# Two cross-attentions and two routed feed-forward layers on one core: exponent scores in pairs, attention outputs in halves, five spread transfers, new orders

**Profiler page.** The page is one execution under the profiler, slowest core; times in us unless marked ns, Lnnn a source line. Parts: engine busy times, 40 slices in busy tenths (PEclk is TensorE's granted clock), DMA queues, the critical chain, the costliest instruction groups (busy, mean ns, idle before and its releaser), DMA issues.

```text
span 234.8 us, 4722 instructions
## 1 busy us (share of the span) xinstructions
PE 227.8 (97%) x1429; PEld 168.4 (72%) x1429; DVE 165.4 (70%) x472; ACT 160.1 (68%) x382; POOL 125.9 (54%) x126
## 2 busy tenths in 40 slices
PE   7999999999999999999999999999999999999994
PEld 3577756954888898899455565488788788888873
DVE  3789982798676953599589794547697567566874
ACT  2599988986747648744789779973848656754551
POOL 0756784596038936996363303005974826754460
PEclk9999999999999999999999999999999999999999
DMA  6980000000049919700600000029000252000002
GB/s 205 232 260 6 0 3 0 3 0 3 3 105 243 383 43 203 157 0 3 208 8 4 6 0 6 0 49 312 3 0 1 70 204 89 0 3 0 3 0 89
DMA packets 9421, 17.06 MB, mean 73 GB/s; under 512 B 3587, under 2 KB 4836, under 8 KB 9014
## 3 DMA queue, kind: packets, MB, share of 16 engines
q1 hardware_dynamic: 9174, 16.45, 24.2%
q10 hardware_dynamic: 224, 0.32, 0.4%
HBM read 16.08 MB, written 0.62 MB: 71 GB/s over the span
## 4 chain that ended last, share of the span: by engine, by line
PE 87%; DVE 5%; ACT 2%; DMA 2%; issue 2%; SPq 1%; DVEq 0%
PE psum L1116 12%; PE psum L1119 11%; PE psum L1117 11%; PE psum L1268 7%; PE psum L1326 5%; PE psum L1186 4%; PE psum L1376 4%; PE psum L1275 3%; PE psum L1277 3%; PE psum L1276 3%; PE psum L1228 3%; PE psum L1219 3%; PE psum L1197 3%; DMA ctxT<-in_ctxT 2%; PE psum L1365 2%
## 5 line engine op out<-in xcount | busy, mean ns | idle before, releaser
L677 POOL TENSOR_TENSOR act_s<-act_s,spread 128x512 f32<-128x512 f32 x48 | 60.8, 1295 | 43.3 <-ACT act_s L763 23.3
L1116 PE MATMUL psum<-xT_hi,w_hi 128*128 128x512 f32 x108 | 44.0, 408 | 0.1
L1119 PE MATMUL psum<-xT_lo,w_hi 128*128 128x512 f32 x108 | 42.2, 391 | 0.0
L1117 PE MATMUL psum<-xT_hi,w_lo 128*128 128x512 f32 x108 | 42.1, 390 | 0.0
L763 ACT ACTIVATE act_s<-psum 128x512 f32<-128x512 f32 x54 | 31.3, 598 | 15.3 <-PE psum L1119 9.8
L957 DVE TENSOR_TENSOR q<-psum,q 128x512 fp32r<-128x512 f32 x35 | 24.1, 690 | 17.4 <-ACT q L773 16.3
L773 ACT CAST q<-psum 128x512 fp32r<-128x512 f32 x35 | 20.5, 587 | 18.6 <-PE psum L1277 13.0
L1094 DVE TENSOR_REDUCE neg_max<-psum 128x2 f32<-128x308 f32 x64 | 25.9, 469 | 4.4 <-PE psum L1326 4.3
L622 POOL TENSOR_TENSOR w_lo<-w_src,w_hi 128x768 fp32r<-128x768 f32 x12 | 21.9, 1832 | 10.8 <-ACT w_hi L692 10.8
L723 ACT ACTIVATE prob<-psum,neg_max 128x154 f32<-128x154 f32 x64 | 24.1, 410 | 2.5 <-DVE neg_max L910 2.3
L628 POOL TENSOR_TENSOR rstd<-vareps,minus_half 128x4 f32<-128x4 f32 x8 | 8.1, 1015 | 32.1 <-DVE vareps L880 32.1
(11 more groups left out here) (161 smaller groups left out, 445.8 us busy)
## 6 DMA issues: line engine op xcount, KB each, us to landing
spread<-cw SPq DMA_DIRECT2D x16, 256.0 KB, 5.5
spread<-cw SPq DMA_DIRECT2D x8, 512.0 KB, 6.2
w_src<-in_w SPq DMA_DIRECT2D x2, 1152.0 KB, 6.1
w_src<-in_w SPq DMA_DIRECT2D x1, 2304.0 KB, 13.3
w<-in_w SPq DMA_DIRECT2D x1, 576.0 KB, 7.0
X<-in_x SPq DMA_DIRECT2D x2, 256.0 KB, 4.7
out<-X SPq DMA_DIRECT2D x4, 128.0 KB, 1.9
wv<-in_wv SPq DMA_DIRECT2D x2, 192.0 KB, 5.1
```

Source lines behind the costliest of these rows:

```text
L677: pool.tensor_tensor(g, g, spread[:, slot, :], ALU.mult).then_inc(weighed, 1)
L1116: pe.matmul(dst, w_hi, xT_hi[:, b, :], start=True, stop=False)
L1117: pe.matmul(dst, w_lo, xT_hi[:, b, :], start=False, stop=False)
L1119: return pe.matmul(dst, w_hi, xT_lo[:, b, :], start=False, stop=True)
```

**Old kernel.**

| quantity | value |
|---|---|
| median of 3 runs | 236.46 us (236.42 to 237.1) |
| the profiled execution's own time | 236.7 us |
| its span in the trace | 234.8 us |
| TensorE busy | 227.8 us (97%) |
| VectorE busy | 165.4 us (70%) |
| ScalarE busy | 160.1 us (68%) |
| GpSimd busy | 125.9 us (54%) |
| granted TensorE clock, mean | 0.999 |
| TensorE share of the chain that ended last | 87% |

**Task.**

```python
def reference(x, ctx_768, ...):          # x (2, 512, 128), ctx (2, 154, 96), float32
    x = x + xattn0(layernorm(x), ctx)    # 8 heads of 64, softmax over 154 keys, out @ Wo + bo
    x = x + ffn0(layernorm(x))           # 16 experts of 64, grouped top-4 routing, a shared part of 128
    x = x + xattn1(layernorm(x), ctx)    # 16 heads of 8
    x = x + ffn1(layernorm(x))           # 8 experts of 256, top-2 routing, a shared part of 256
    return x

# every ffn, with cw[t, e] the routing weight of token t for expert e (zero where not chosen):
#   y[t] = sum_e cw[t, e] * (silu(x[t] @ w1[e]) * (x[t] @ w3[e])) @ w2[e] + shared(x[t])
```

**Modification.**

`expT` (transposed scores of a group of four heads, four banks, one step) becomes two steps of two banks. `wo` and `wo1` become two steps each, of two token tiles and half a bank; their step on VectorE adds its half and takes the statistics of these two tiles at once, and `lnA` of sublayers 1 and 3 takes none. `X` of batch 0 is loaded in two transfers, each with its own semaphore. The routing weights are spread in five transfers, the first two of one slot each, where there were four of two slots. In sublayer 3 the Silu result has seven buffers, four of `act_s` and three of `hid`. The orders of all engines and the banks are new.

```diff
+HIDS3 = 7
+SPREADS = ((0, 1), (1, 2), (2, 4), (4, 6), (6, 8))
...
+    for kind in ("wo", "wo1"):
+        steps += [(kind, b, half) for b in batches for half in range(2)]
...
+    steps += [("expT", b, g, h) for b in batches for g in groups for h in range(2)]
...
 PROGRAM = {
     "PE":
-        "kT.0 kT.1 kT.2 xT.3 kT.4 k1.5 vf.6 q.3 q.2 q.6 xT.4 q.3 scores.6.2 scores.3.5 scores.4.1 scores.0.7 " +
...
-        "pv pv pv scores.3.0 scores.1.4 scores.2.6 wo.5 pT.4 pT.1 pT.0 scores.5.3 pT.2 k1.7 pT.6 k1.0 pT.4 " +
...
-        "score1.5 xT.1 score1.2 score1.3 score1.4 score1.5 score1.2 score1.3 oT.0 qd.1 pv1 mT.3 q1.1.2.5.6 " +
...
-        "h1.6 h3.1 down down yT.2 h3.6 down down yT.6 yT.2 yT.3 last_down.6 last_down.1 ",
+        "kT.0 kT.1 xT.2 kT.3 kT.4 vf.5 q.2 q.4 q.3 xT.2 q.4 scores.3.1 scores.4.5 scores.2.0 scores.6.7 vf.3 " +
...
+        "scores.1.0 pv pv pv pv scores.4.2 scores.0.1 scores.5.7 pT.3 wo.4 pT.2 pT.3 wo.0 scores.2.1 pT.5 " +
+        "pT.7 pT.0 pT.4 vf1.2 k1.5 pT.7 pT.1 xT.3 vs1.0 k1.4 pT.7 pT.0 pT.3 gate.1 rest.0.3.7.2 pv pv pv pv " +
...
+        "score1.1 qd.5 oT.2 mT.1 q1.5.6.4.3 pv1 score1.5 score1.2 score1.6 score1.1 score1.0 expR.5 score1.2 " +
...
+        "h3.5 yT.6 down down yT.5 last_down.2 yT.6 yT.4 last_down.5 ",
...
-        "lnB exp xT pv1 split exp qd pv1 mT q1copy q1copy q1copy q1copy split expR exp exp expR exp exp split " +
+        "lnB xT exp pv1 qd exp mT q1copy q1copy pv1 q1copy q1copy expR expR " + 8 * "exp " +
...
+        def act_buf(n):
+            if n < first_split:
+                return act_s[:, n % HIDS, :]
+            k = (n - first_split) % HIDS3
+            return act_s[:, k, :] if k < HIDS else hid[:, k - HIDS + 1, :]
...
-            load(X[:, 0:T, :], a["x"][:, 0:T, :], "x0")
+            for t in (0, 2):
+                load(X[:, t:t + 2, :], a["x"][:, t:t + 2, :], f"x0_{t}")
...
                 if kind == "lnA":
                     s, b = step[1:]
-                    if s == 0:
-                        dve.wait_ge(loaded[f"x{b}"], 16)
+                    if (s, b) == (0, 1):
+                        dve.wait_ge(loaded["x1"], 16)
                     settle()
-                    for t in range(T):
+                    for t in range(T) if s in (0, 2) else ():
+                        if (s, b) == (0, 0) and t % 2 == 0:
+                            dve.wait_ge(loaded[f"x0_{t}"], 16)
                         note(dve.bn_stats(stats[:, b, t, :], X[:, b * T + t, :]))
...
-                elif kind in ("wo", "wo1", "res"):
+                elif kind in ("wo", "wo1"):
+                    b, half = step[1:]
+                    wait_filled(dve, step)
                     if kind == "wo":
                         dve.wait_ge(bo_added, position[("bo", b)])
+                    xb = X[:, b * T + 2 * half:b * T + 2 * half + 2, :]
+                    settle()
+                    moved(dve.tensor_tensor(xb, bank(step)[:, 0:2 * P].rearrange("p (t d) -> p t d", t=2), xb, ALU.add), step)
+                    wait_moved(dve, step)
+                    for t in (2 * half, 2 * half + 1):
+                        note(dve.bn_stats(stats[:, b, t, :], X[:, b * T + t, :]))
...
                 elif kind == "expT":
-                    b, g = step[1:]
+                    b, g, h = step[1:]
                     pe.wait_ge(nm_placed[b][g // 2], 16)
-                    for j in range(4):
-                        wait_bank_free(pe, step + (j,))
-                    for j in range(4):
+                    keys = [("expT", b, g, 2 * h + j) for j in range(2)]
+                    for key in keys:
+                        wait_bank_free(pe, key)
+                    for key in keys:
```

More of the change, by code:

```diff
@@ L99, in all_steps @@
         steps += [(kind, b, p) for b in batches for p in range(PAIRS)]
-    for kind in ("vf", "rest", "wo", "bo"):
+    for kind in ("vf", "rest", "bo"):
         steps += per_batch(kind)
+    for kind in ("wo", "wo1"):
+        steps += [(kind, b, half) for b in batches for half in range(2)]
     steps.append(("vs",))
@@ L124, in all_steps @@
     steps.append(("sel",))
-    for kind in ("vf1", "qd", "q1", "onT", "wo1"):
+    for kind in ("vf1", "qd", "q1", "onT"):
         steps += per_batch(kind)
@@ L132, in all_steps @@
     steps += [("score1", b, t, g, half) for b in batches for h in range(2) for t in range(T) for g in REST_SETS[h] for half in range(2)]
-    for kind in ("expR", "expT"):
-        steps += [(kind, b, g) for b in batches for g in groups]
+    steps += [("expR", b, g) for b in batches for g in groups]
+    steps += [("expT", b, g, h) for b in batches for g in groups for h in range(2)]
     steps += [("exp", b, g, j) for b in batches for g in groups for j in range(4)]
-    steps += per_sublayer("store", (1, 3)) + [("spread", s, b, c) for s in (1, 3) for b in batches for c in range(SLOTS // 2)]
+    steps += per_sublayer("store", (1, 3)) + [("spread", s, b, c) for s in (1, 3) for b in batches for c in range(len(SPREADS))]
     steps += [("out", b, half) for b in batches for half in range(2)] + [("fetch", "w13_1"), ("fetch", "w2_1")]
@@ L146 @@
     "PE":
[24 rows of a table removed]
-    "ACT":
-        "lnB split xT kT kT kT k1 lnB kT split q xT q split " + 16 * "score " +
-        "pT pT score score score score pT score pT score score pv score pv pv pv score score score score " +
[4 rows of a table removed]
-        6 * "exp " +
-        "lnB exp xT pv1 split exp qd pv1 mT q1copy q1copy q1copy q1copy split expR exp exp expR exp exp split " +
[L180 to L185, removed]
@@ L186 @@
-    "DVE":
[L187 to L198, removed]
[25 rows of a table added]
@@ new lines @@
+    "ACT":
+        "lnB split xT kT kT kT kT lnB q xT q " + 8 * "score " + "k1 " + 8 * "score " +
+        "pT score score score score pT split pT pT score score split place_k1 pv score k1 pv score pv pv " +
+        "score place_k1 score place_k1 score score score score score pT score lnB pT xT split split pT pT k1 " +
+        "gate place_k1 split pv pv pv pv k1 h1 place_k1 place_k1 place_k1 cwT place_k1 place_k1 place_k1 " +
+        "place_k1 place_k1 lnB h1 xT place_k1 place_k1 h1 h1 h1 gate " + 6 * "h1 " +
+        "split cwT split h1 lnB h1 xT split h1 qd split place_k1 q1copy q1copy q1copy q1copy h1 split " +
+        "place_k1 h1 split h1 h1 mT expR expR " + 6 * "exp " +
+        "lnB xT exp pv1 qd exp mT q1copy q1copy pv1 q1copy q1copy expR expR " + 8 * "exp " +
+        "split mT split pv1 pv1 expR exp exp onT expR exp exp exp exp mT exp exp pv1 lnB pv1 xT exp exp exp " +
+        "expR expR exp exp exp exp split exp route h1 pv1 pv1 hsplit cwT h1 h1 h1 h1 onT h1 h1 hsplit h1 h1 " +
+        "h1 hsplit hsplit h1 h1 lnB h1 hsplit xT " + 3 * "hsplit h1 " +
+        "hsplit hsplit hsplit h1 hsplit hsplit h1 route hsplit hsplit hsplit h1 h1 h1 hsplit cwT h1 h1 hsplit " +
+        "h1 hsplit h1 ycopy " + 4 * "h1 hsplit " +
+        "hsplit hsplit h1 hsplit hsplit hsplit hsplit h1 h1 h1 hsplit hsplit h1 h1 ycopy hsplit hsplit h1 " +
+        "hsplit hsplit ycopy ycopy ",
@@ new lines @@
+    "DVE":
+        "lnA lnA xT sel q q vf xT " + 8 * "score " +
+        "vf norm q q score score score score norm vs k1 score score score score pT norm pT q q pT score norm " +
+        "score score score pT vf1 pT pT pT score pT score score norm score k1 score norm score score score " +
+        "score score pT wo pT norm wo score lnA score pT pT norm vf1 pT pT vs1 xT pT pT gate route route " +
+        "route route wo wo k1 lnA k1 h3 xT gate h3 " + 3 * "h3 route " +
+        "h3 h3 route h3 h3 res lnA h3 xT h3 h3 qd h3 score1 score1 score1 score1 h3 " + 13 * "score1 " +
+        "h3 h3 h3 h3 score1 score1 score1 score1 res lnA " + 7 * "score1 " + "xT score1 score1 score1 score1 qd oT " +
+        16 * "score1 " + "oT " + 10 * "score1 " + "oT oT " + 6 * "score1 " +
+        "wo1 wo1 lnA oT xT oT gate route route h3 oT oT h3 hsplit wo1 wo1 lnA h3 hsplit h3 h3 hsplit hsplit " +
+        "h3 h3 h3 hsplit xT hsplit hsplit h3 gate route hsplit h3 h3 hsplit h3 hsplit hsplit h3 h3 hsplit h3 " +
+        "hsplit route hsplit h3 hsplit hsplit h3 h3 h3 h3 hsplit hsplit hsplit hsplit h3 h3 h3 hsplit hsplit " +
+        "h3 hsplit h3 h3 hsplit h3 hsplit hsplit h3 hsplit h3 hsplit hsplit h3 " + 3 * "h3 hsplit " +
+        "hsplit h3 h3 hsplit hsplit h3 res res res res last_res last_res ",
@@ L199 @@
     "Pool":
[L200 to L203, removed]
+        "lnA split lnA bo norm norm norm norm bo norm split split place_k1s place_k1s norm norm lnA norm " +
+        "split split split lnA place_k1s place_k1s " + 8 * "weigh " +
@@ L204 @@
+        "split lnA weigh weigh weigh weigh split weigh weigh weigh weigh split split split split lnA split " +
+        "split lnA split weigh weigh weigh lnA " + 29 * "weigh ",
     "SP":
-        "store spread spread spread spread fetch store spread spread spread spread place_max fetch place_max " +
```

(104 more changed lines are left out.)

**Estimate beforehand.** The prediction took TensorE to bound the kernel, busy for 227.8 of 234.8 us. Gains of 2.8 us less 0.9 us for new waits gave 236.5 - 1.9 = 234.6 us, with a range of 231.4 to 237.6.

**After the run.** The kernel needs nearly the same time, 0.47% less.

| | before | changed |
|---|---|---|
| median | 236.68 us (4 runs, 236.42 to 237.1) | 235.71 us (4 runs, 235.41 to 235.76) |
| ratio to before | | 0.9953, 95% interval 0.9937 to 0.9968 |
| span in the trace | 234.8 us | 233.8 us |
| TensorE's last matmul starts at | 231.7 us | 230.4 us |

What follows compares the result with a forecast made beforehand.

Steps and rivals of the forecast that it cites:

- The change takes no matmul away: Whole kernel: halves and pairs cut the same columns into other steps; only the chain's other 13%, about 30 us, can be won.
- the 0.9 us that the prediction took back for unknown new waits: Mainly second attention: complete re-ordering makes waits the old trace can't show, ScalarE and VectorE being close behind TensorE; 0.9 us loss.
- 0.4 us at the start: Start: two k1 matmuls (0.81 us) leave the place ahead of the first q products; weight split bounds these soon after.
- 0.5 us at each of two transitions: At 43.5 and 160.6 us: one half's add and statistics run under the second half's matmuls; 1.0 us in all.
- 0.7 us as pv1 covers the copies of q1: At 123 us: pv1 behind q1 covers part of four ScalarE copies of q1 (2.06 us); 0.7 us gain.
- 0.4 us at the end: End: first last_down goes in front of four transposes of 0.69 us, where TensorE waited for the copies; 0.4 us gain.
- 0.3 us from more Silu buffers and the first single-slot spread: These loosen waits of GpSimd and ScalarE that TensorE mostly doesn't see; 0.3 us gain.
- The rival: Second attention: late ScalarE or VectorE steps stall TensorE a few times for about 1 us; 238 us, chance of slower 0.20.

Runs made afterwards that it cites:

- the first kernel: The changed kernel's code with its new orders up to the first attention's output projection (about 64 us), the old orders from there on: 240.65 us, ratio 1.0164.

**Why the prediction was right in direction and range, and too large in size.**

It forecast 234.6 us from 236.5 us, a gain of 1.9 us; 1.0 us was measured (236.68 to 235.71 us, ratio 0.9953, interval 0.9937 to 0.9968). TensorE bounds the kernel, as it said: time lost there stays lost. A kernel whose orders, joined of new and old, made TensorE lose 3.6 us at about 64 us took 240.65 us, against 237.25 us for the same code with the old orders throughout.

**The main cause of the gain** is that the statistics of two tiles are taken as soon as their half of the first attention's output is added, together with an order in which GpSimd waits for them. With the changed kernel's orders and the statistics taken late the kernel took 236.4 us against 236.66 us, ratio 0.9999 (0.9983 to 1.0015): 0.7 us of the 1.0 us gone by the medians, all of it by the ratio. In the old order GpSimd was busy with a softmax product until 47.1 us, and the variance was there at 46.8 us; in the new one GpSimd is free earlier, waits 0.35 us with early statistics and 1.56 us with late ones, and hands 0.84 us on to a softmax product that TensorE waits for. So the early statistics need the new order: with every part of the change but the old orders TensorE stood at 137 us where it stood in the kernel before (0.08 us behind). That kernel took 237.09 us against 236.66 us, ratio 1.0015 (1.0005 to 1.0024), but this time holds a loss of 0.86 us at the second attention's output projection (137 to 141 us), where the second half needs a bank of its own and either of the two banks tried made TensorE wait. A second source of the gain is the last feed-forward sublayer, below.

Step by step:

- **"The change takes no matmul away; halves and pairs cut the same columns into other steps."** This is the step that failed. It priced `expT` by its columns. Four of these matmuls of 32 rows run side by side in 0.43 us, and a lone pair takes 0.43 us as well. With all eight groups cut apart in the kernel before, and nothing else changed, it took 239.8 us against 236.5 us, 3.3 us more. The changed kernel has seven lone pairs, and its 32 `expT` matmuls take 5.54 us in place of 3.89. This 1.65 us is more than the 0.9 us that the prediction took back for unknown new waits. That the pairs also remove waits for four free banks at once may be, but a changed kernel with the pairs joined was not tried, so their net worth there is open.
- **0.4 us at the start, as the k1 matmuls leave the place ahead of the first q product.** Missed, with the wrong sign. The first q product starts at 10.98 us, 10.97 before. What bounds it is a copy of the layer norm's result on VectorE, which ends at 10.9 us in both kernels, and not the weight split, which was done at 10.2 us. The two k1 matmuls had filled a hole there (0.81 us at 9.45 us) and cost TensorE time of their own later on. At 24 us the changed kernel had lost 1.19 us more than the kernel before. It made up 0.92 us of this by 40 us, still ahead of the first add; by which step of the new order is open.
- **0.5 us at each of two transitions from halves and early statistics.** The first is worth more: the early statistics alone bring 0.8 us by the traces, 0.7 to 1.1 us by the times. An add and statistics less stand ahead of the variance, as the prediction had it (0.43 and 0.49 us in place of 0.70 and 0.89), but what turns that into time is GpSimd, which waits for the variance only in the new order. At the second the early statistics are worth nothing: with late statistics the distance to the changed kernel was 0.84 us at 64 us and 0.76 us at 226 us. Yet the transition itself, with its add and statistics, left the chain: from 160 to 170 us TensorE lost 0.39 us less than before in the changed kernel and 0.35 us less with all parts and the old orders.
- **0.7 us as pv1 covers the copies of q1.** The copies of 2.06 us left the chain, and pv1 stands behind q1 at 122 us. But the wait moved ahead of q1, where the two steps of transposes take 0.83 and 0.89 us from start to start (0.36 and 0.53 us before): from 118 to 124 us TensorE lost 1.82 us before and 1.83 us after, and up to 126 us the gain is 0.2 us. Over the whole stretch from 64 to 160 us the changed kernel lost 0.38 us, with the 1.65 us of the `expT` pairs in it.
- **0.4 us at the end.** 0.05 us: from the start of the last `down` matmul to the end of the span it is 5.30 us before and 5.25 us after. TensorE fills its wait with a `last_down` half, but the last copy, transposes, adds and store behind it set the end.
- **0.3 us from more Silu buffers and the first single-slot spread.** Not measured apart. In the last feed-forward sublayer (160 to 226 us) TensorE lost 0.60 us in place of 1.36 us. All parts with the old orders made it 1.02 us, and that 0.34 us all lies before 170 us, where the second transition is, so it may be the halves and not the buffers. The other 0.42 us belong to the new orders: a kernel in which only the orders behind about 144 us were new lost 0.72 us less there than the kernel before, nearly the changed kernel's 0.76 us. These are single traces; the time of that kernel, 237.47 us, doesn't show it, as TensorE was 1.2 us behind the kernel before at 160 us.

That the total came out right in direction and within the range is in part luck: three terms brought little or nothing (the start, the copies of q1, the end), a cost of 1.65 us stood against 0.9 us held back for all unknown waits, and the first transition and the last sublayer's orders brought more than they were given.

The rival, 238 us by several new stalls of about 1 us in the second attention, did not come: from 64 to 160 us 0.38 us were lost net.

**What to carry to other kernels.**

Matmuls of 32 rows that run side by side are priced by the group, as these were (0.43 us for four and for two): halving a group halves the work and not the time, so by these numbers a cut can pay only where the wait for the banks is longer than a whole group. Early intermediate results pay where an engine in the chain stands waiting for them; look for the engine with idle time before its use, here GpSimd, in the order in which they will be used. Before moving a matmul out of the way of a critical one, see whether it stood in a hole: here the critical one then started no earlier (10.98 against 10.97 us), and the moved one took its time elsewhere. A step that is halved needs a bank for its second half: in the old order each of the two banks tried made TensorE wait, and cost 1.0 us at that place (3.06 us in place of 2.02).

**What the runs showed of the hardware.**

TensorE's clock fell after waits of 2.29 and 2.55 us in the middle of a busy kernel. The kernel with the new orders in the first attention only stood idle for 2.29 us at 64 us. Its stretches of 4 us from 64 us on (us, then busy time of each engine, granted clock, DMA share, GB/s):

```profile
64.00:68.00 4.00, 1.85 (x6) 1.53 (x7) 2.67 (x11) 3.69 (x8) 2.08 (x5) 0.88 0.07 16
68.00:72.00 4.00, 4.00 (x17) 3.20 (x17) 0.00 (x0) 0.07 (x1) 1.46 (x5) 0.70 0.77 201
72.00:76.00 4.00, 4.00 (x27) 3.39 (x26) 1.58 (x3) 3.97 (x7) 2.90 (x3) 1.00 1.08 241
```

Its matmuls of 512 columns then started 0.43 us apart in place of 0.23 us. The kernel whose old order began at 148 us stood idle for 2.55 us and had a granted clock of 0.50, the 1.2 GHz level, from 150 to 154 us. The Trainium skill, page TensorE: Matmul & The Clock Gate, section on the HAM clock gate, names 1.2 and 2.4 GHz as the two states of this gate; the distances agree, 0.43 us being near twice 0.23 us. Three of the first kernel's four runs had a mean clock of 0.991 to 0.993 and took 240.51 to 240.82 us, the fourth 1.000 and 239.5 us: the same kernel doesn't always lower the clock. Only one of the four was profiled, so whether the fourth waited as long is not known.
